# Turning one-hots as packed 32-bit words, and splitting messages by truncation, in a graph network kernel

## The edit

In the building stage the one-hots are multiplied by a matrix of byte weights (56, 56 x 256, 56 x 65536, 56 x 16777216 on four rows of a column) in place of the identity, so that one fp32 result holds four 8-bit values; ScalarE converts both turned matrices of a group to 32-bit integers in one instruction. VectorE's share of that eviction and the scratch tile for the turned destinations go. In the message stage the upper half of an fp32 value, read in place as bf16, is its first part; no conversions are left, ScalarE scales bins 4 to 6 of 7 and VectorE bins 0 to 3, and the adding up runs 5 groups behind. The subtractions write fp32. The core of the diff:

```diff
@@ -184,6 +187,13 @@
+            step(nc.vector.tensor_scalar(k.byte[:, :], k.iota[:, 0:P // 4], -4.0, k.pcol[:, 0:1], ALU.mult, ALU.add))
+            step(nc.vector.tensor_scalar(k.pack[:, :], k.byte[:, :], 0.0, float(HOT), ALU.is_equal, ALU.mult))
+            for t in range(1, 4):
+                step(nc.vector.tensor_scalar(k.pack_more[:, :], k.byte[:, :], float(t), float(HOT) * 256.0 ** t,
+                                             ALU.is_equal, ALU.mult))
+                step(nc.vector.tensor_tensor(k.pack[:, :], k.pack[:, :], k.pack_more[:, :], ALU.add))
             nc.vector.memset(k.ones[:, :], 1.0).then_inc(s["made"], 1)
...
@@ -715,16 +725,14 @@
         places = sb("places", [P, NG, 2, G * P], U8)
-        hot = sb("hot", [P, NG, 3, G * P], U8)
-        hot_d = sb("hot_d", [P, 2, G, P], U8)
+        hot = sb("hot", [P, NG, 4, G * P], U8)
         counts = sb("counts", [P, 2, G, P], BF16)
         rows = sb("rows", [P, 2, PARTS * D], BF16)
-        src_ps = ps("src_ps", [P, 8, P])
-        dst_ps = ps("dst_ps", [P, 8, P])
+        word_ps = [ps(f"word_ps{i}", [P, 2, G, WORDS]) for i in range(2)]
         cnt_ps = ps("cnt_ps", [P, 8, P])
         sum_ps = ps("l0_ps", [P, G, D])
...
@@ -749,42 +757,36 @@
-                                     hot[:, g, :, :]).then_inc(stored[g], 16)
+                                     hot[:, g, 0:3, :]).then_inc(stored[g], 16)
...
-                def turn(r, g, first):
+                def turn(r, g, b, first):
                     q = r * NG + g
                     pe.wait_ge(s["hotT"], q + 1)
-                    if not (first and g == 0):
-                        pe.wait_ge(s["hot_ready"], q)
+                    if not first:
+                        pe.wait_ge(s["hot_ready"], q - 1)
+                    elif g > 1:
+                        pe.wait_ge(s["hot_ready"], g - 1)
                     hold_waits(pe, s)
-                    for j in range(G):
-                        last = nc.tensor.matmul(src_ps[:, j, :], hot[:, g, 0, j * P:(j + 1) * P].bitcast(FP8), k.identb[:, :],
-                                                start=True, stop=True)
-                    last.then_inc(s["src_turned"], 1)
-                    if not (first and g == 0):
-                        pe.wait_ge(s["hot_d_low"], q)
-                        pe.wait_ge(s["hot_d_high"], q)
-                    hold_waits(pe, s)
-                    for j in range(G):
-                        last = nc.tensor.matmul(dst_ps[:, j, :], hot[:, g, 1, j * P:(j + 1) * P].bitcast(FP8), k.identb[:, :],
-                                                start=True, stop=True)
-                    last.then_inc(s["dst_turned"], 1)
+                    for end in range(2):
+                        for j in range(G):
+                            last = nc.tensor.matmul(word_ps[(b + g) % 2][:, end, j, :],
+                                                    hot[:, g, end, j * P:(j + 1) * P].bitcast(FP8), k.pack[:, :],
+                                                    start=True, stop=True)
+                    last.then_inc(s["turned"], 1)
 
                 def count(q, g, b, first=False):
                     if not (first and g == 0):
                         pe.wait_ge(s["counts_ready"], q)
                     pe.wait_ge(s["hot_ready"], q + 1)
-                    pe.wait_ge(s["hot_d_low"], q + 1)
-                    pe.wait_ge(s["hot_d_high"], q + 1)
                     hold_waits(pe, s)
                     for j in range(G):
                         last = nc.tensor.matmul(cnt_ps[:, j, :], hot[:, g, 2, j * P:(j + 1) * P].bitcast(FP8),
-                                                hot_d[:, (b + g) % 2, j, :].bitcast(FP8), start=True, stop=True)
+                                                hot[:, g, 3, j * P:(j + 1) * P].bitcast(FP8), start=True, stop=True)
@@ -816,11 +818,6 @@
             def _(act):
-                def take_dst_low(q, g, b):
-                    act.wait_ge(s["dst_turned"], q + 1)
-                    nc.scalar.activation(hot_d[:, (b + g) % 2, 0:LOW, :], dst_ps[:, 0:LOW, :], ACT.Copy,
-                                         scale=float(HOT)).then_inc(s["hot_d_low"], 1)
-
...
@@ -828,17 +825,18 @@
                 def row(r, b, nth, first):
                     for g in range(NG):
-                        act.wait_ge(s["src_turned"], r * NG + g + 1)
+                        act.wait_ge(s["turned"], r * NG + g + 1)
                         if not first:
                             act.wait_ge(stored[g], r * 16)
-                        nc.scalar.activation(hot[:, g, 2, :].rearrange("p (j e) -> p j e", e=P), src_ps[:, 0:G, :],
-                                             ACT.Copy, scale=float(HOT)).then_inc(s["hot_ready"], 1)
+                            act.wait_ge(s["counted"], (r - 1) * NG + g + 1)
+                        nc.scalar.activation(hot[:, g, 2:4, :].rearrange("p a e -> p (a e)").bitcast(I32),
+                                             word_ps[(b + g) % 2][:, :, :, :].rearrange("p a j w -> p (a j w)"),
+                                             ACT.Copy).then_inc(s["hot_ready"], 1)
                         if g == 0:
 
                             nc.scalar.activation(rows[:, b, :].rearrange("p (a d) -> p a d", d=D),
                                                  k.table_s[:, bass.ds(r, 1), :, :].rearrange("p r a d -> p (r a) d"),
                                                  ACT.Copy).then_inc(s["rows_ready"], 1)
-                        take_dst_low(r * NG + g, g, b)
                         if g >= 1:
                             take_counts(r * NG + g - 1, g - 1, b)
                         elif not first:
@@ -851,11 +849,6 @@
-                def take_dst_high(q, g, b):
-                    dve.wait_ge(s["dst_turned"], q + 1)
-                    dve.tensor_scalar(hot_d[:, (b + g) % 2, LOW:G, :], dst_ps[:, LOW:G, :], float(HOT), None, ALU.mult)\
-                        .then_inc(s["hot_d_high"], 1)
 
...
@@ -869,16 +862,11 @@
-                        if g >= 1:
-                            take_dst_high(r * NG + g - 1, g - 1, b)
-                        elif not first:
-                            take_dst_high(r * NG - 1, NG - 1, 1 - b)
...
@@ -1229,7 +1217,8 @@
-    LATE = min(4, NG - 1)
+    LATE = min(5, NG - 1)
+    LOW = min(4, G - 1)
@@ -1238,13 +1227,14 @@
-        message = sb("message", [P, NG, G, D], F32)
+        message = sb("message", [P, NG, G, PARTS, D], F32)
         total = sb("total", [P, 2, D], F32)
-        parts = sb("message_parts", [P, NG, G, PARTS, D], BF16)
-        row_ps = [ps(f"row_ps{i}", [P, 8, D]) for i in range(4)]
+        low_ps = [ps(f"low_ps{i}", [P, 8, D]) for i in range(3)]
+        high_ps = [ps(f"high_ps{i}", [P, 8, D]) for i in range(3)]
         sum_ps = [ps(f"sum_ps{i}", [P, PARTS * D]) for i in range(2)]
+        top = message[:, :, :, :, :].bitcast(BF16).rearrange("p g j c (d two) -> p g j c d two", two=2)
...
@@ -1272,13 +1262,15 @@
                 def gather(q, r, g, b, nth):
+                    back = 2 if b == 0 and g < 2 else 3
                     pe.wait_ge(loaded[b][g], nth * 16)
-                    pe.wait_ge(s["scaled"], q + 1)
+                    pe.wait_ge(s["low_scaled"], q + 4 - back)
+                    pe.wait_ge(s["high_scaled"], q + 4 - back)
                     hold_waits(pe, s)
                     for j in range(G):
                         for part in range(PARTS):
-                            last = nc.tensor.matmul(row_ps[g % 4][:, j, :],
-                                                    hot[:, b, g, 0, j * P:(j + 1) * P].bitcast(FP8),
+                            rows = low_ps[(b * NG + g) % 3][:, j, :] if j < LOW else high_ps[(b * NG + g) % 3][:, j - LOW, :]
+                            last = nc.tensor.matmul(rows, hot[:, b, g, 0, j * P:(j + 1) * P].bitcast(FP8),
                                                     k.table_d[:, g * G + j, part, :],
                                                     start=part == 0, stop=part == PARTS - 1)
                     last.then_inc(s["gathered"], 1)
@@ -1290,10 +1282,8 @@
                     hold_waits(pe, s)
                     for j in range(G):
                         t = g * G + j
-                        last = nc.tensor.matmul(sum_ps[b][:, :],
-                                                hot[:, b, g, 1, j * P:(j + 1) * P].bitcast(FP8),
-                                                parts[:, g, j, :, :].rearrange("p c d -> p (c d)"),
-                                                start=t == 0, stop=t == NB - 1)
+                        last = nc.tensor.matmul(sum_ps[b][:, :], hot[:, b, g, 1, j * P:(j + 1) * P].bitcast(FP8),
...
@@ -1307,30 +1297,26 @@
+                act.sem_inc(s["high_scaled"], 3)
...
-                def second(q, r, g, b):
-                    act.wait_ge(s["rest_ready"], q + 1)
-                    nc.scalar.activation(parts[:, g, :, 1, :], message[:, g, :, :], ACT.Copy)\
```

(63 more changed lines are left out.)

1 line of the change is left out of this document (removed).

## The program it belongs to

```
h = maximum(layernorm(x), 0);  x = x + segment_sum(h[src], dst)        # 6250 nodes, 64 features, 200000 edges
h = maximum(layernorm(x), 0);  out = h
for l in range(3):
    f1 = relu(h[src] @ nb_W[l] + nb_b[l]);  f2 = relu(h[dst] @ self_W[l] + self_b[l])
    a  = relu(concat(f1, f2) @ att1_W[l] + att1_b[l]) @ att2_W[l] + att2_b[l]
    mask = clip(sigmoid(a) * 1.5 - 0.45, 0, 1)
    d    = clip((segment_sum(mask, src) + 1e-6) ** -0.5, 0, 10)
    h    = segment_sum((mask * d[src] * d[dst])[:, None] * h[dst], src)
    out  = out + h
x = x + out
```

## The kernel as it stood

| what | value |
|---|---|
| time, median (lowest to highest) | 4698.56 us (4697.19 to 4701.59) |
| profiled execution: its own time, its span | 4695.09 us, 4693.4 us |
| busy: TensorE, VectorE, ScalarE, GpSimd | 4160.4, 4004.9, 2568.3, 2387.4 us |
| building: comparison, VectorE L870 | 343 of 1181 ns |
| building: turned source, ScalarE L834 | 343 of 1088 ns |
| building: counts, ScalarE L826 | 343 of 1105 ns |
| building: adding, VectorE L862, one in the timeline | 0.61 us |
| gathering matmul of 64 columns, from one to the next (21 in 0.78 us, L1280) | 0.037 us |
| messages: scaling, VectorE L1368 | 1029 of 611 ns |
| messages: first and second part, ScalarE L1327, L1318 | 1029 of 578 and of 564 ns |
| messages: first subtraction, GpSimd L1342 | 1029 of 1070 ns |
| messages: second subtraction, VectorE L1353 | 1029 of 916 ns |

### One profiled run, no edit

How to read it: one execution, slowest core, us unless ns; L and a number is a source line. 1 busy time by engine, 2 the same in 40 slices (tenths; PEclk the granted TensorE clock), 3 DMA queues, 4 the chain that set the end, 5 groups by cost and what they waited for, 6 DMA issues and landing times. The chain is left out here.

```text
span 4693.4 us, 254410 instructions
## 1 busy us (share of the span) xinstructions
PE 4160.4 (89%) x100368; PEld 3931.9 (84%) x100369; DVE 4004.9 (85%) x6206; ACT 2568.3 (55%) x4057; POOL 2387.4 (51%) x3439
## 2 busy tenths in 40 slices
PE   5888859999995999979998999979998899979997
PEld 5888848888884999968886899978887899978887
DVE  6666679999996788889997788889997788879998
ACT  4666649999992111157775111147776211137776
POOL 4555537777772222257775122247776222237776
PEclk7777769999997999989998999989999999989999
DMA  1000028999992677746662677746663577756664
GB/s 28 1 1 1 1 59 260 267 268 263 270 268 80 227 242 239 239 136 161 161 161 61 233 239 241 246 145 162 161 161 92 195 239 239 245 160 161 162 161 131
DMA packets 532061, 793.98 MB, mean 169 GB/s; under 512 B 66324, under 2 KB 466120, under 8 KB 531976
## 3 DMA queue, kind: packets, MB, share of 16 engines
q1 hardware_dynamic: 499048, 714.07, 48.2%
q0 software_dynamic: 32928, 78.72, 8.2%
HBM read 672.34 MB, written 120.24 MB: 169 GB/s over the span
## 5 line engine op out<-in xcount | busy, mean ns | idle before, releaser
L1113 PE MATMUL pre_ps<-rows_a,hotT_a 128*128 128x64 bf16 x21609 | 1287.1, 193 | 48.3 <-DMA hotT_a<-hot_scratch 27.3
L1342 POOL TENSOR_TENSOR message<-message,message_parts 128x448 f32<-128x448 f32 x1029 | 1100.8, 1070 | 438.7 <-ACT message_parts L1327 428.5
L1113 PE MATMUL pre_ps<-table,hotT_a 128*128 128x64 bf16 x21609 | 1288.0, 193 | 7.3 <-issue 7.3
L1113 PEld LDWEIGHTS pre_ps<-rows_a,hotT_a 128*128 128x128 fp8e4 x21609 | 1130.6, 98 | 56.0 <-issue 55.9
L1113 PEld LDWEIGHTS pre_ps<-table,hotT_a 128*128 128x128 fp8e4 x21609 | 1131.5, 98 | 7.9 <-issue 7.7
L1353 DVE TENSOR_TENSOR message_parts<-message,message_parts 128x448 bf16<-128x448 f32 x1029 | 943.0, 916 | 2.3 <-ACT message_parts L1318 2.1
L1193 DVE SCALAR_TENSOR_TENSOR weighed<-pre_ps,w 128x448 f32<-128x448 f32 x1029 | 643.1, 625 | 312.6 <-PE pre_ps L1113 220.4
L1280 PE MATMUL row_ps<-table,hot_b 128*128 128x64 bf16 x21609 | 803.6, 194 | 68.2 <-DMA hot_b<-hot_scratch 65.2
L1293 PE MATMUL sum_ps<-message_parts,hot_b 128*128 128x192 bf16 x7203 | 760.2, 245 | 89.2 <-DVE message_parts L1353 75.1
L1280 PEld LDWEIGHTS row_ps<-table,hot_b 128*128 128x128 fp8e4 x21609 | 756.9, 98 | 83.1 <-issue 82.9
L1327 ACT ACTIVATE message_parts<-message 128x448 bf16<-128x448 f32 x1029 | 594.6, 578 | 419.5 <-DVE message L1368 419.3
(11 more groups left out here) (148 smaller groups left out, 5718.9 us busy)
## 6 DMA issues: line engine op xcount, KB each, us to landing
hotT_a<-hot_scratch SPq DMA_DIRECT2D x1029, 224.0 KB, 4.6
hot_b<-hot_scratch SPq DMA_DIRECT2D x1029, 224.0 KB, 2.6
hot_scratch<-hot SPq DMA_DIRECT2D x343, 336.0 KB, 6.0
hot_a<-hot_scratch SPq DMA_DIRECT2D x147, 784.0 KB, 5.1
places<-slots_scratch POOLq DMA_DIRECT2D x686, 112.0 KB, 5.8
out<-res SPq DMA_DIRECT2D x1, 1536.0 KB
slots_scratch<-bins SPq DMA_DIRECT2D x49, 12.5 KB
raw<-in_src SPq DMA_DIRECT2D x1, 768.0 KB
```

The costliest lines, as they stand in the source:

```text
L1113: last = nc.tensor.matmul(pre_ps[g][:, j, :], hotT[:, b, g, end, j * P:(j + 1) * P].bitcast(FP8), table, start=end + part == 0, stop=end = ...
L1342: pool.tensor_tensor(message[:, g, :, :], message[:, g, :, :], parts[:, g, :, 0, :], ALU.subtract).then_inc(s["rest_ready"], 1)
```

## Forecast, written ahead of the run

It took DMA traffic to bound the building stage after the change and TensorE the message stage: 4698.6 - 41 (building) - 46 (message) + 3 (pipeline edges) = 4614 us, range 4550 to 4690 us.

## Timing with the edit

Faster: a run takes 3.5% less time than it did.

The changed kernel takes 4534.93 us (median of 4 runs, 4528.35 to 4543.88) against 4699.0 us: ratio 0.9652, 95% interval 0.964 to 0.9664, so 164 us faster. The forecast was 4614 us, with a range of 4550 to 4690 us.

A forecast was written before the change was run, and what follows sets the result against it.

The forecast's parts named there:

- the reserve read from the DMA share: Building stage: a DMA share of 0.92 leaves at most 0.08 of 2.16 us per group; 0.12 us taken, 41 us saved.
- would leave the path: Building stage: with evictions removed or halved, ScalarE needs about 0.58 + 1.10 us per group and no longer sets the pace.
- TensorE's 1.31 us: Message stage: TensorE's floor per group, from 0.57 us sums and 0.80 us gather minus 0.07 us waits; the limit after the change.
- the 0.07 us above it: Message stage: the sums' average wait per group; 0.045 us of it expected as gain, times 1,029 groups, 46 us saved.
- the pace of 1.38 us: Message stage: time per group before the change, from one VectorE scaling to the next, taken as set by VectorE.
- moving three bins of the scaling to ScalarE: Message stage: VectorE scales four bins instead of seven, about 0.24 us less, and then lies near 1.2 to 1.3 us.
- GpSimd's overlap: Message stage: VectorE's subtraction stays at 0.92 us or grows towards 1.05 us as GpSimd's subtraction overlaps it more.
- the step from one to the next at 0.037 us: Pitch of 64-column matmuls, used in the building stage for the 14 matmuls of 32 columns, within TensorE's about 1.7 us.
- 3 us of loss for the longer pipeline: Edges of the three stages: the longer pipeline costs about 3 us, added to the forecast time.
- The feared way to a slowdown: Message stage sums: strided operand read a third slower, 0.76 us for 0.57; 82 us slower, 4781 us; chance of slower 0.08.

## Review

### Why the prediction was wrong

The forecast was 4614 us, faster by 85 us; the kernel was faster by 164 us. The direction held, and the gain of each of the two stages was forecast at about half of what came. The main cause of the gain in the message stages is that GpSimd's subtraction no longer waits for a ScalarE conversion: with the conversions dropped and no bins moved to ScalarE those stages took 146 us less, and scaling three bins on ScalarE took 60 us of that away again. In the building stage the cause is ScalarE's shorter work, some 70 us.

**Building stage: the step that failed is the reserve read from the DMA share.** I predicted that ScalarE, busy for 735.92 of 741 us, would leave the path, which held: with one extra ScalarE copy of 896 values per group in the changed kernel the stage went from 665 back to 732 us, where it had been 737 us. But I had then held that a DMA share of 0.92 at 265 GB/s "leaves at most 0.08" of the 2.16 us per group, which is 59 us in all, and took 41 us of it. The traces show 294 to 306 GB/s at a share of 0.96 to 0.97, and 268 GB/s at 0.92 once ScalarE is loaded again. The share is no measure of the reserve here: it rose by 0.04 when the throughput rose by 11%. The gain was 73 us in the traced run and up to 99 us in other kernels with the same building stage. What sets the stage's pace now isn't settled. VectorE waits 40 us for stores, GpSimd about 50 us for VectorE, and a store takes 9.3 us to land instead of 6.0 us, which points to the DMA, but no run with less or more traffic was made.

**Message stage: the step that failed is that TensorE's 1.31 us would be the limit, so that the 0.07 us above it was all there was to gain.** I said that VectorE set the pace of 1.38 us, that moving three bins of the scaling to ScalarE would free it, and that TensorE would then take over, for 46 us. Measured were 86 us. VectorE was indeed never idle, but its own work wasn't the limit; the moved bins brought no gain; and TensorE didn't take over.

- VectorE was full only because its subtraction was held up by GpSimd's. That instruction took 0.63 us at its shortest and 0.92 us on average before. With GpSimd's subtraction cut to 4 bins in the changed kernel, that of the other three left out, VectorE's took 0.66 us on average where it had taken 0.97 us there, for the same elements, and the kernel 4384.55 us. I had expected GpSimd's overlap to lengthen it to as much as 1.05 us, but counted that as VectorE's own load. The traces show the two taking turns. VectorE's subtraction ended 0.48 us after the end of a GpSimd one in 1026 of 1029 groups before the change and in 885 after it, and GpSimd's ended 0.79 us after the end of a VectorE one in 882 of 1029 after it. One turn each is 0.48 + 0.79 = 1.27 us, and that was the pace inside a row with VectorE scaling three, four or seven bins. The pair is the limit after the change.
- Before the change the turns ran through ScalarE's conversion. From the start of one GpSimd subtraction to the start of the next but one, the timeline shows its own 1.04 us, 0.48 us to the end of VectorE's, less the 0.07 us by which VectorE's next scaling starts sooner, 0.65 us until ScalarE starts to convert, and 0.58 + 0.08 us until GpSimd starts: 2.76 us for two groups, or 1.38 us. Without the conversion the same loop would be about 1.05 us, an estimate from these rows, and so below the pair's 1.27 us.
- TensorE's floor is 1.21 us, seen from one gather to the next with GpSimd's work cut. My 1.31 us subtracted from the pace only the waits that the profile lists. A gathering matmul is shown as 0.19 us long, but the next one starts after 0.029 us, so that twenty-one are shown as 0.78 us and give way to the next group after 0.61 us: an idle stretch of up to 0.17 us lies hidden under the last one. I had put the step from one to the next at 0.037 us, by dividing the 0.78 us by 21, and that was too long for the same reason. Before the change the floor was 0.61 + 0.57 = 1.18 us, and the shortest stretch from a gather to the sums in that trace, 0.61 us, could have told it.
- The gain didn't come from the bins. With all seven bins on VectorE, the truncation kept, the kernel took 4463.63 us, 71 us less than the changed kernel, 60 of them in the message stages. It came from the splitting by truncation, which drops ScalarE's two conversions: GpSimd had idled about 0.33 us per group behind the first of them (361 us in all, stage starts left out) and now runs back to back inside a row. ScalarE's three bins take about 60 us of that gain away: GpSimd stands idle for 0.77 to 1.12 us between rows, 133 us in all, against 17 us with the bins on VectorE. The timeline puts this down to ScalarE's order of work: it waits, in the row looked at for 2.69 us, for the reduction of the row before, and only then goes on scaling. That is read, not shown by a run: with the finishing of rows moved from ScalarE to VectorE a gap stayed, 96 us in all, and the message stages took 22 us longer.

So of the 166.7 us between the two traces, 73 us are from the building stage, of which 67 us were lost again with the extra copy on ScalarE; 86 us are net from the message stage, where the splitting by truncation, with the new lag and buffers, gave 1459.0 - 1312.8 = 146 us and the moved bins took 60 us; and 8 us lie elsewhere, where I had put 3 us of loss for the longer pipeline. The lag of five groups, the three PSUM buffers, the later place of the row's reduction and the subtraction written as fp32 weren't tried apart from the truncation. The trace before leaves the lag and the buffers little to gain: the loop above doesn't pass TensorE, for which VectorE's scaling waited 17.1 us in the whole program.

The feared way to a slowdown, a read of every second 16-bit value that is slower by a third, came only as a trace of it: seven of the sums' matmuls went from 0.574 to 0.600 us from start to start, 4.5% more, or 0.026 us per group, which cost nothing while TensorE wasn't the limit. The Trainium skill, page "SBUF — State Buffer", section "Specifications (TRN2)", asks for at least two hits in each line of 16 bytes for full bandwidth, which a step of 4 bytes meets with four hits; the trace agrees in that no large penalty came, but not to the last 4.5%, whose cause no run shows.

On the pair of subtractions, the Trainium skill, same page, section "SBUF: two separate sides", describes the pair of ports that VectorE and GpSimd share as "an **exclusive lock**, not a bandwidth split", taken for a whole instruction, also by a VectorE instruction with two SBUF inputs against a GpSimd one that reads SBUF. VectorE's subtraction has two SBUF inputs; its scaling has one, the mask, and its 410 ns didn't grow. The traces agree that the two take turns and that the scaling stays out of it, but not quite on the whole instruction: the shortest lengths, 0.93 and 0.61 us, add up to 1.54 us, and the measured turns are 0.79 and 0.48 us, so 0.13 to 0.14 us of each lie under the other. Here the measurement decides.

### What to carry to other kernels

An engine that is busy all the time isn't shown to be the limit: compare the mean of its instructions with their shortest, and where they differ look for the engine that overlaps them, before moving elements off it. Read what a stream of matmuls needs from start to start, and not from the length of the merged row. A DMA share above 0.9 said little here of what was left; take the reserve from the best throughput that a trace shows, or state it as unknown. Before giving a bulk step to an engine, look for what that engine waits for in order: the three bins on ScalarE, which also waits for each row's reduction, cost 60 us here.

### What the runs showed of the hardware that was not expected

A VectorE subtraction of 448 fp32 values with both inputs in SBUF took 0.61 us at its shortest and 0.75 to 1.34 us when held up by GpSimd's, and GpSimd's took 0.93 us at its shortest and 1.31 us when held up by VectorE's. Both are shown as busy while held up. They took turns, with 0.48 us from GpSimd's end to VectorE's and 0.79 us from VectorE's end to GpSimd's, and so ran at 1.27 us per pair, less than the sum of 1.54 us. VectorE's scalings from PSUM stayed at 0.41 to 0.42 us (256 values) and 0.61 us (448 values) throughout. The DMA engines' share was 0.92 at 265 to 268 GB/s and 0.96 to 0.97 at 294 to 306 GB/s, with the same transfers. A building stage that ScalarE no longer paced took 639 to 665 us in six kernels' traces, a spread of 4%, while the message stages of one kernel agreed within about 1 us from layer to layer.
